# Grouping the values product of a four-head attention by key tile: two query halves in one block of TensorE

**Profiler page.** How to read it: one execution, slowest core, us unless ns; L and a number is a source line. 1 busy time by engine, 2 the same in 40 slices (tenths; PEclk the granted TensorE clock), 3 DMA queues, 4 the chain that set the end, 5 groups by cost and what they waited for, 6 DMA issues and landing times. The chain is left out here.

```text
span 4136.7 us, 39834 instructions
## 1 busy us (share of the span) xinstructions
PE 3551.8 (86%) x13360; PEld 1989.1 (48%) x13360; DVE 2737.8 (66%) x2366; ACT 1412.0 (34%) x1487; POOL 1490.3 (36%) x616
## 2 busy tenths in 40 slices
PE   5889889889889889889889888799999789477776
PEld 2434434434434434434434433577776578255555
DVE  2875876775775776776686683577777642556766
ACT  1342352352352352352352352222222121244443
POOL 0352353353353353253263263233333300123334
PEclk8999999999999999999999999899999999689988
DMA  2101101101101101200200300100000020200000
GB/s 80 42 1 47 47 1 42 52 1 41 52 1 41 52 1 34 59 1 19 74 1 7 75 1 10 42 20 30 30 20 20 21 86 1 107 21 31 30 30 31
DMA packets 41372, 134.79 MB, mean 33 GB/s; under 512 B 8544, under 2 KB 9568, under 8 KB 40928
## 3 DMA queue, kind: packets, MB, share of 16 engines
q1 hardware_dynamic: 39008, 124.01, 10.2%
q0 software_dynamic: 2176, 8.39, 0.5%
HBM read 48.21 MB, written 33.55 MB: 20 GB/s over the span
## 5 line engine op out<-in xcount | busy, mean ns | idle before, releaser
L474 POOL TENSOR_TENSOR l_sums<-l_sums,l_probs 128x1024 f32<-128x1024 f32 x296 | 796.0, 2689 | 411.8 <-ACT l_probs L548 399.0
L973 DVE TENSOR_REDUCE l_mcol<-l_slot 128x1 f32<-128x1024 f32 x640 | 764.0, 1218 | 256.3 <-PE l_slot L679 248.7
L679 PE MATMUL l_slot<-l_stack 96*128 96x512 f32 (+2 forms) x2304 | 773.4, 457 | 185.8 <-ACT l_probs L548 95.6
L548 ACT ACTIVATE l_probs<-l_slot 128x1024 f32<-128x1024 f32 x640 | 635.7, 1025 | 743.4 <-PE l_slot L679 350.4
L679 PEld LDWEIGHTS l_slot<-l_stack 96*128 96x128 f32 (+2 forms) x2304 | 412.8, 199 | 637.6 <-ACT l_probs L548 229.8
L474 POOL TENSOR_TENSOR l_sums<-l_probs 128x1024 f32<-128x1024 f32 x56 | 139.4, 2490 | 608.4 <-ACT l_probs L548 596.7
L987 DVE TENSOR_TENSOR l_sums<-l_sums,l_probs 128x1024 f32<-128x1024 f32 x184 | 293.4, 1595 | 1.0
L774 PE MATMUL l_out<-l_probs,l_v 128*32 128x512 f32 x2048 | 291.8, 647 | 0.0
L811 PE MATMUL l_out<-l_probs,l_v 128*128 128x512 f32 x512 | 263.0, 640 | 21.4 <-ACT l_probs L548 21.4
L802 PE MATMUL l_slot<-l_stack 128*128 128x512 f32 x768 | 271.8, 462 | 0.0
L2097 POOL TENSOR_TENSOR l_sum<-l_sum,l_probs 128x1024 f32<-128x1024 f32 x48 | 120.9, 2519 | 212.9 <-ACT l_probs_hi L2156 212.9
(11 more groups left out here) (267 smaller groups left out, 6107.5 us busy)
## 6 DMA issues: line engine op xcount, KB each, us to landing
l_stack<-l_probs SPq DMA_DIRECT2D x384, 128.0 KB, 2.7
l_x<-x SPq DMA_DIRECT2D x32, 1024.0 KB, 5.0
l_combined<-x SPq DMA_DIRECT2D x8, 1024.0 KB, 6.2
x<-l_qm_km SPq DMA_DIRECT2D x8, 1024.0 KB, 4.1
x<-l_res SPq DMA_DIRECT2D x8, 1024.0 KB, 4.0
x<-l_x SPq DMA_DIRECT2D x8, 1024.0 KB, 4.0
out<-l_res POOLq DMA_DIRECT2D x8, 1024.0 KB, 4.5
l_w<-w SPq DMA_DIRECT2D x1, 2256.0 KB, 8.6
```

The lines of the kernel that those rows point to most:

```text
L474: pool.tensor_tensor(dst, dst if t > 1 else pr[:, tile_at[hd, 0] % RING], pr[:, tile_at[hd, t] % RING], ALU.add)\
L548: act.activation(pr[:, e % RING], slots.tile(f"s_{hd}_{t}")[:], ACT.Exp, scale=scale).then_inc(exped.sem, 1)
L679: mm = pe.matmul(out, l, r[:, h * HALF:(h + 1) * HALF], start=i == 0, stop=i == len(left) - 1)
L973: dve.tensor_reduce(mcol[:, i, t:t + 1], slots.tile(job)[:], AX.X, ALU.max).then_inc(slots.free_sem(job), 1)
```

**Starting point.**

| What the page says | Value |
|---|---|
| Span of the profiled execution | 4136.7 us (timed runs: 4137.1, 4137.44, 4138.99) |
| PE busy | 3551.8 us, 86% |
| DVE busy | 2737.8 us, 66% |
| ACT busy | 1412.0 us, 34% |
| POOL busy | 1490.3 us, 36% |
| L774 values product | 2048 matmul records, 291.8 us busy |
| L973 maxima on DVE | 640, 1218 ns each |
| L987 sums on DVE (adding to a sum) | 184, 1595 ns each |
| L474 sums on POOL (adding to a sum) | 296, 2689 ns each |
| L548 exponentials on ACT | 640, 1025 ns each |

**Task.**

```python
qh = split_heads(sh @ wq.T)          # 8 heads of 32 channels, 1024 positions
kh = split_heads(enc @ wk.T)
vh = split_heads(enc @ wv.T)
scores = jnp.einsum('bhqd,bhkd->bhqk', qh, kh) / math.sqrt(hd)
probs = jax.nn.softmax(scores, axis=-1)
standard_out = jnp.einsum('bhqk,bhkd->bhqd', probs, vh)
...
for wqm, wkm, wvm in ((wq0, wk0, wv0), (wq1, wk1, wv1)):   # two big heads of 128 channels
    sc = jnp.einsum('bqd,bkd->bqk', msh @ wqm.T, enc @ wkm.T) / math.sqrt(128)
    parts.append(jnp.einsum('bqk,bkd->bqd', jax.nn.softmax(sc, axis=-1), enc @ wvm.T))
```

**Modification.** After the second and the fourth head of a step the kernel before issued one query half of the values product of the step before. Now both halves are issued after the fourth head. The same products are made, with the same operands.

```diff
@@ -855,8 +855,9 @@
                             row(n, row_after[g, t, j])
                         if (g, t, j) == (1, 0, HG - 1):
                             group_den(n, 0)
-                        if k and j % 2:
-                            group_pv(n, *steps[k - 1], j // 2)
+                        if k and j == HG - 1:
+                            for h in range(NHALF):
+                                group_pv(n, *steps[k - 1], h)
                 pe.wait_ge(vecs.sem, vecs.done(n, "big_lo3"))
                 big_scores(n, 0, 0)
                 for h in range(NHALF):
```

**Estimate beforehand.** In group steps TensorE was not the only bound: VectorE was nearly full and slots made waits. Gains of 1 us twice plus 0.3, less 0.8, gave 1.5 us a sample, 12 us for eight: 4126 us, between 4104 and 4150.

**Outcome.** Change in run time: +0.46%.

The kernel after took 4157.77 us (median of 6 runs, 4147.98 to 4172.02) against 4138.22 us before (6 runs, 4136.86 to 4141.38): a ratio of 1.0046, with a 95% interval of 1.0032 to 1.006. It is slower by about 20 us; the forecast was 12 us faster.

The account below looks back on a forecast made before the run.

Parts of the forecast that it names:

- The clearer gain is at the ring: Third step of groups 0 and 1: the half moved behind the fourth head fills TensorE's wait; 1 us gained each.
- The joined pair: Group steps: two lone halves take 2 x 1.06 us, joined 1.92 us; 0.3 us gained from the unsaturated steps.
- About 0.8 us lost per step of group 1 that ran without a wait: Few group 1 steps: halves no longer hide the mid-step slot wait; 0.8 us of lost hiding entered the sum.
- The row read for it: Profile row for group 1 steps without a wait, read by the forecast as 6 jobs in 1.66 us.
- slot jobs: Products going through the three PSUM slots; forecast at about 0.43 us each in a group 0 half step.
- The way to the other side: Unbroken slot jobs wait in every group 1 step: 4 us a sample less 2, about 4153 us; slower, chance 0.23.
- The sum: Per sample: 1 us for each of two third steps, plus 0.3 us, less 0.8 us lost hiding: 1.5 us gained.

**Why the prediction was wrong.**

The kernel was forecast at 4126 us and took 4157.77 us, 20 us more than before. A sample has 16 group steps, numbered here from 0; group 1 begins with step 8. Each step has two halves of a values product (one for each half of the queries) and, for each head, a scores product whose exponential ScalarE takes. The main cause: in steps 8 and 9 TensorE has a wait of about 2 us in the middle of the step, and the change moved the first half of the values product from ahead of it to behind it. That costs 36.5 us over eight samples (the two steps sum to 183.1 us instead of 146.6), against 15 us by which the rest of the layer was shorter. With these two steps alone put back, the kernel took 4127.63 us, faster than before by 0.24%; with these two steps alone changed it took 4171.8 us, slower by 0.83%.

- **"The clearer gain is at the ring" (the eight tiles that hold exponentials), 1 us in the third step of each group.** Right for group 0: TensorE's wait there fell from 3.57 to 1.18 us in the sample read, and the third and fourth steps together from 20.10 to 18.63 us on average. Wrong for group 1: its third step took 8.90 us before and after. There the wait for the ring hangs on VectorE, which takes a maximum, a sum of 2.7 us, a maximum and a sum of 2.2 us in a row, in both kernels at the same times after the step's start; a later wait of TensorE in that step fell from 1.42 to 0.72 us, and the step did not get shorter.
- **The joined pair saves 0.2 us, at most 0.35 us with the switch, mostly off the path.** Right in size: the pair takes 1.92 us, and the product is busy for 22.8 us less over the kernel. Group 0 as a whole gave 9.3 us, less than the 11.8 us of its third and fourth steps; its other six steps together took 2.5 us back, so none of the 0.2 us a step shows there.
- **About 0.8 us lost per step of group 1 that ran without a wait.** Near in size where it applies: step 12, the quickest, went from 5.19 to 5.88 us, and step 14 gave 0.73 us back; that VectorE's backlog is why was not shown. Steps 10 to 15 together came out 2.3 us shorter. The row read for it holds six matmuls in 1.66 us, which are three slot jobs of two matmuls each and not six jobs; so a job took 0.55 us there, where 0.43 was counted. The way to the other side was argued from these steps (4 us a sample); the time came near its 4153 us by luck, not for its reason.
- **The step that failed: all halves were treated as cover for waits of 0.3 us for a slot, and the steps with longer waits were put at nothing.** The sum (1.5 us gained a sample) left out the passage from group 0 to group 1, where other work (a row of maxima copied by ScalarE, four copies for the big heads, the denominators) makes long waits at fixed places. Before, a half stood ahead of them. Steps 8 and 9 lost 4.6 us a sample, three times the gain forecast. Of this 0.76 us at step 8 is displaced work, and in step 9 the next scores came behind two halves instead of one.
- **The granted clock was left out.** In step 8 the wait grew from 1.16 to 2.16 us, and between 0.4 us before its end and 1.1 us after it the clock fell from 2.4 to 1.2 GHz, in all eight samples (in none before), so that in the sample read the denominators' product took 3.37 us instead of 1.92. From its first to its last start it took 2.19 to 2.58 us in all eight samples after and 1.33 us in all of before. A filler of zero products in the old place of the half, with all real work left where the change put it, kept the clock at 2.4 GHz and brought the step from 11.27 to 9.29 us and the kernel to 4148.34 us. In step 9 the clock is low in both kernels, and the moved half fell under it: 3.64 us of values product behind the wait, where one half took 1.94. How much of step 9's 1.8 us is the clock and how much the place was not measured apart. The Trainium skill, page "TensorE: Matmul & The Clock Gate", section "A second HAM failure mode: psum-queue depth-cycling", describes a kernel whose short, frequent idle gaps between groups of matmuls made the clock swing between its two levels. This trace agrees: in the sample read no single wait before the drop in step 8 was longer than 2.16 us, and in its group 0 the clock fell at 514.26 us with no wait over 0.41 us since it had last risen, at 493.78 us.

The joined block itself was not the trouble: placed after the second head in steps 8 and 9, ahead of the long waits, and after the fourth elsewhere, it gave 4117.96 us, 0.45% faster than before.

**What to carry to other kernels.**

When work that nobody waits for is moved within an in-order queue, look at each irregular step, not only the steady one: such work belongs ahead of the longest wait, and moved behind it, it delays what others wait for. TensorE's granted clock should be read around each wait that the move lengthens: in step 8 a wait longer by one microsecond cost two more microseconds through the clock. The 0.2 us of joining two blocks is small beside what the place of the joined block cost or gained, so the place has to be chosen for each step.

**What was not expected of the hardware.**

- The zero products made the kernel faster. Adding about 1 us of work to TensorE's queue shortened the step by 2.0 us, because the granted clock stayed at 2.4 GHz (1.00 in the window, against 0.84). Products with a zero weight tile were enough for that.
- The clock also fell where all waits are short. In the second sample after the change it fell to 1.2 GHz in the seventh step of group 0, and no wait of TensorE since the clock had last risen was over 0.41 us. Before the change it never fell there, with waits of up to 0.34 us. What tips it stays open.
- The runs of the kernels with joined halves in the other steps spread widely: 4147.98 to 4172.02 us for the kernel after, 4114.52 to 4135.95 us with steps 8 and 9 put back, 4136.17 to 4152.57 us with the zero products, but 4170.87 to 4173.77 us in four runs with steps 8 and 9 alone joined and 4133.23 to 4142.56 us in twenty runs before. In the trace of after, step 8 takes 10.8 to 11.0 us in six samples and 12.3 to 12.4 us in two, and the two are those with 13.7 us instead of 10.2 us of half clock in steps 8 and 9. That the spread of the runs comes from this was not tested.
